# Weights applied before the down projection, block results scattered with adding DMAs into two accumulators: a WKV and mixture-of-experts kernel on one core

## The chip, the cores and the metric

One Trainium2 chip, one of its cores. The metric is device time in microseconds (us) of one launch. Times inside a profile count from the span's first instruction.

## The reference

`x` is 16 sequences of 128 tokens with 256 channels in f32, so 2048 tokens. Cut to what matters:

```python
x = x + wkv(layernorm(x), ctx)                      # a decayed running ratio along the tokens
xt = layernorm(x).reshape(2048, 256)
scores = softmax(xt @ Wg.T)                         # 16 experts in 4 groups
# the 2 groups with the highest maximum are kept, and of their experts the 4 with the highest scores
combine = zeros(2048, 16).at[token, topi].add(scores[token, topi])
h = silu(einsum('td,eid->eti', xt, W1)) * einsum('td,eid->eti', xt, W3)     # 176 inner channels
y = einsum('etd,te->td', einsum('eti,edi->etd', h, W2), combine)
z = (silu(xt @ Ws1.T) * (xt @ Ws3.T)) @ Ws2.T       # 2 shared experts' worth, for every token
x = x + y + z
```

## The kernel before

The first part runs the WKV recurrence for four groups of four sequences (DVE scans, with PE transposes and ACT exponentials around it), and between its steps the shared experts ("ffn" units, slots 0 and 1 of the weights). A list `order`, written by the generator `first_part`, gives every engine the same sequence of steps. Then come the softmax of the router's logits, the top-4 choice, and the lists: each token-expert pair is given a place in one of 79 blocks (`BLK`) of 128 rows, where a block belongs to one expert. Two one-hot matrices for each of 64 (choice, tile) pairs are multiplied on PE into `pk[7]`, and `rows()` on DVE turns the result into two tables of indices: `rows_in` (which token's row a place reads) and `rows_out` (where its result goes; an empty place has an index out of bounds and is skipped).

All loads and plain stores stand on the queue of SP, which is in order: the inputs of the four groups, the weights in five chunks (`load_weights`), and, after the weights, four stores of `xhat` (the normalised rows, the source of the later gathers), with the load of the last group's context, `load_ctx(3)`, behind the first of them. There is one `xhat` tile: ACT writes it for group g only when the store of group g-1 has landed (`xhat_stored`).

Then the block loop. For block i POOL gathers 128 rows of `xhat_rows` into one of four buffers `g_rows`, PE transposes them (`x_turn`), multiplies by the expert's W1 and W3, ACT applies silu, DVE multiplies the halves (L1097), PE transposes and multiplies by W2, ACT copies the result to one of four `y_rows`, and POOL scatters it to `pair_rows`, which has four rows for each token. POOL's queue alternates one gather and one scatter, and a gather runs 11 blocks ahead of the scatter beside it in the queue. Registers with each block's expert are read from `block_slot` by PE, four blocks at a time in the loop. `run_blocks` unrolls 8 blocks ahead of a loop of 17 rounds of 4.

In the last part SP loads `pair_rows` in 32 pieces of 256 KB (L410), DVE multiplies each of the four rows of a token by its weight `topv` and adds it to `base` (64 instructions, L1110), and SP stores `base` to the output in eight pieces (L413).

Of the kernel before, what the change touches and what calls it, by code (L numbers as in the profile page):

```python
# [32 lines left out]
LATE = 9  # L33
# [6 lines left out]
PAD = 100000.0  # L40
# [6 lines left out]
def xattn_moe_kernel(nc, x, ctx, decay, first, wg, w13, w2, out):  # L47
    xhat_dram = nc.dram_tensor("xhat_rows", [NT, C], F32, kind="Internal").ap()
    pair_dram = nc.dram_tensor("pair_rows", [TOP * NT, C], F32, kind="Internal").ap()
# [3 lines left out]
    pair_t = pair_dram.rearrange("(k j p) c -> p k j c", p=P, k=TOP)  # L53

    with ExitStack() as stack:
# [14 lines left out]
        z13, zw2 = LATE * 4 * I * 4, LATE * 2 * C * 4  # L70
# [70 lines left out]
        RING = 16  # L141
        t1 = [starts[1] - last13]
# [5 lines left out]
        kth = place("kth", [P, BW], F32, t1)  # L148
# [3 lines left out]
        listed = place("listed", [P, TOP, BW], F32, t3)  # L152
        filled = place("filled", [P, TOP, BW], F32, t3)
# [33 lines left out]
        pairs_in = place("pairs_in", [P, TOP, NB, C], F32, [here[0]])  # L187
# [14 lines left out]
        CHUNKS = [(0, 2), (2, 5), (5, SL - LATE), (SL - LATE, SL - LAST), (SL - LAST, SL)]  # L202
# [3 lines left out]
        pairs_loaded = [[sem(f"pairs_loaded{i}_{k}") for k in range(TOP)] for i in range(NB // 2)]  # L206
# [34 lines left out]
        gathered = [sem(f"gathered{i}") for i in range(4)]  # L241
# [127 lines left out]
        def _(sp):  # L369
# [41 lines left out]
            for n in range(NB // 2):  # L411
                sp.wait_ge(summed, 2 * n + 2)
# [4 lines left out]
        def _(pool):  # L417
# [12 lines left out]
            pool.memset(ones[:], 1.0).then_inc(consts_ready, 1)  # L430
            pool.iota(iota_row[:], [[1, P]], base=0, channel_multiplier=0,
# [50 lines left out]
            pool.wait_ge(xhat_stored, 16 * G)  # L482
            pool.wait_ge(rows_ready, 1)
# [280 lines left out]
        def _(dve):  # L764
# [7 lines left out]
            def after(n):  # L772
                dve.wait_ge(vstep, n)
# [378 lines left out]
```

## Time and profile before

| | |
|---|---|
| time, median of 3 runs | 445.57 us (445.21 to 447.65) |
| profiled execution, its own time | 446.15 us |
| its span, first to last instruction | 444.4 us |
| PE busy | 324.1 us (73%) |
| DVE busy | 209.3 us (47%) |
| POOL busy | 191.1 us (43%) |
| ACT busy | 160.0 us (36%) |
| DMA | 45.48 MB |

The span lies inside the execution's own time, 1.75 us shorter here. The busy shares are averages over stages that have different limits; PE's busy time counts pipelined matmuls. POOL's busy time in an indirect DMA is that of issuing it, not of moving its bytes.

### The profile page before, as it was taken

Reading aid. Unit: us, or ns where it says so; the run is one execution under the profiler, and the core shown is the slowest. Engines: PE = TensorE matmul, PEld = TensorE weight load, DVE = VectorE, ACT = ScalarE, POOL = GpSimd, SP = SyncE. Lnnn points to the kernel's source line nnn. Section 1 sums busy time; section 2 is a strip of 40 time slices with the busy share of each in tenths; the row PEclk is TensorE's granted clock in tenths of the full one; section 3 lists DMA queues with packets and bytes.
Section 4 is the critical chain, followed back from the end, with each engine's and each line's share of the span. In section 5 each row is a group of like instructions: output and inputs, shape, how many; then the busy total and the mean of one; then the engine's idle time right before and its main releaser. Section 6 shows DMA issues by size and latency. Waiting matters only on the chain.

```text
span 444.4 us, 6114 instructions
## 1 busy us (share of the span) xinstructions
PE 324.1 (73%) x1495; PEld 238.5 (54%) x1496; DVE 209.3 (47%) x583; ACT 160.0 (36%) x458; POOL 191.1 (43%) x230
## 2 busy tenths in 40 slices
PE   0111287498799486979999999999999999995000
PEld 0101165276577254545777777777777776774000
DVE  5259979499793889980111111111111111110796
ACT  1531445242435011121545454545555554443000
POOL 1121201100001005726677777777777777775000
PEclk9999999699999689755999999999999999998555
DMA  7710497400101000003232332333232323430899
GB/s 243 240 45 1 160 322 206 136 0 2 47 0 49 1 0 0 2 0 91 75 101 91 101 98 93 95 98 106 86 103 91 97 83 98 104 81 1 293 349 303
DMA packets 24928, 45.48 MB, mean 102 GB/s; under 512 B 4401, under 2 KB 18743, under 8 KB 24223
## 3 DMA queue, kind: packets, MB, share of 16 engines
q1 hardware_dynamic: 17327, 26.53, 18.7%
q0 software_dynamic: 7584, 18.76, 14.0%
q8 instruction: 6, 0.10, 0.1%
q14 instruction: 11, 0.09, 0.1%
HBM read 32.69 MB, written 14.55 MB: 106 GB/s over the span
## 4 chain that ended last, share of the span: by engine, by line
PE 44%; DVE 21%; issue 20%; POOL 7%; DMA 4%; ACT 1%; SPq 1%; POOLq 0%; DVEq 0%; ACTq 0%
PE bank L636 33%; PE bank L630 4%; PE bank L641 4%; DVE base L1110 3%; POOL g_rows L487 3%; DVE hot_q L1029 2%; DVE den L872 2%; DVE hot_blk L1032 2%; PE bank L690 2%; POOL pair_rows L498 2%; POOL rstd L454 2%; DMA g_rows<-xhat_rows,rows_in 1%; DMA pairs_in<-pair_rows 1%; DVE stats L813 1%; DMA wg_raw<-in_wg_dram 1%
## 5 line engine op out<-in xcount | busy, mean ns | idle before, releaser
L636 PE MATMUL bank<-w_raw,x_r 128*128 x316 | 109.0, 469 | 0.0
L1097 DVE TENSOR_TENSOR h<-h,bank 128x176 f32<-128x176 f32 x79 | 26.7, 338 | 171.4 <-ACT h L609 171.4
L487 POOL DMA_INDIRECT g_rows<-xhat_rows,rows_in x79 | 77.0, 974 | 35.1 <-issue 16.5
L498 POOL DMA_INDIRECT pair_rows<-y_rows,rows_out x79 | 79.7, 1009 | 26.3 <-issue 21.9
L636 PE MATMUL bank<-w_raw,h_r 88*128 x316 | 81.4, 379 | 0.1
L636 PEld LDWEIGHTS bank<-w_raw,h_r 88*128 88x128 f32 x316 | 59.6, 190 | 20.6 <-issue 0.5
L636 PEld LDWEIGHTS bank<-w_raw,x_r 128*128 128x128 f32 x316 | 55.0, 194 | 17.5 <-issue 1.0
L451 POOL TENSOR_SCALAR vpe<-mv 128x4 f32<-128x4 f32 x8 | 3.0, 376 | 116.3 <-DVE mv L817 116.3
L636 PE MATMUL bank<-w_raw,s_x 128*128 128x352 f32 x128 | 49.5, 514 | 1.6 <-DVE h L833 1.6
L609 ACT ACTIVATE h<-bank 128x176 f32<-128x176 f32 x79 | 25.1, 317 | 65.6 <-PE bank L636 65.6
L690 PE MATMUL bank<-w_raw,h_s 88*128 88x256 f32 x128 | 40.5, 448 | 10.7 <-DVE base L839 10.7
L641 PE MATMUL bank<-ident,h 128*88 128x128 f32 x222 | 44.0, 280 | 0.0
L615 ACT ACTIVATE h_r<-bank 88x256 f32<-88x256 f32 x79 | 30.0, 379 | 35.9 <-PE bank L641 35.9
L690 PEld LDWEIGHTS bank<-w_raw,h_s 88*128 88x128 f32 x128 | 28.0, 225 | 22.0 <-issue 12.7
L641 PEld LDWEIGHTS bank<-ident,h 128*88 128x88 f32 x222 | 28.2, 127 | 15.1 <-issue 2.1
L478 POOL TENSOR_SCALAR hot_blk<-iota_row,blkf,token 128x80 f16<-128x80 f16 x24 | 16.3, 691 | 38.2 <-DVEq L1016 35.1
L630 PE MATMUL bank<-ident,g_rows 128*128 128x128 f32 x158 | 31.4, 282 | 1.8 <-DMA g_rows<-xhat_rows,rows_in 1.7
L1110 DVE SCALAR_TENSOR_TENSOR base<-pairs_in,topv,base 128x256 f32<-128x256 f32 x64 | 25.8, 480 | 12.6 <-DMA pairs_in<-pair_rows 12.6
L602 ACT ACTIVATE x_r<-bank 128x256 f32<-128x256 f32 x79 | 29.9, 379 | 4.6 <-PE bank L630 4.6
L620 ACT ACTIVATE y_rows<-bank 128x256 f32<-128x256 f32 x79 | 29.4, 372 | 2.1 <-PE bank L636 1.0
L636 PEld LDWEIGHTS bank<-w_raw,s_x 128*128 128x128 f32 x128 | 24.4, 212 | 10.4 <-issue 2.5
L585 ACT ACTIVATE h_s<-bank 88x256 f32<-88x256 f32 x32 | 12.1, 378 | 42.2 <-PE bank L641 42.2
(136 smaller groups left out, 331.9 us busy)
## 6 DMA issues: line engine op xcount, KB each, us to landing
pairs_in<-pair_rows SPq DMA_DIRECT2D x32, 256.0 KB, 7.1
w_raw<-in_w_dram SPq DMA_DIRECT2D x3, 1056.0 KB
w_raw<-in_w_dram SPq DMA_DIRECT2D x1, 2112.0 KB
x_in<-in_x_dram SPq DMA_DIRECT2D x4, 512.0 KB, 5.0
v_in<-in_ctx_dram SPq DMA_DIRECT2D x4, 512.0 KB, 7.4
xhat_rows<-xhat SPq DMA_DIRECT2D x4, 512.0 KB, 2.9
out_dram<-base SPq DMA_DIRECT2D x8, 256.0 KB, 6.2
w_raw<-in_w_dram SPq DMA_DIRECT2D x2, 704.0 KB
```

Source lines behind the costliest of these rows:

```text
L487: pool.indirect_dma_start(g_rows[:, i % 4, :], None, xhat_dram, bass.IndirectOffsetOnAxis(ap=rows_in[:, i:i + 1].bitcast(U32), axis=0)).th ...
L498: pool.indirect_dma_start(pair_dram, bass.IndirectOffsetOnAxis(ap=rows_out[:, i:i + 1].bitcast(U32), axis=0), y_rows[:, i % 4, :], None, b ...
L602: act.activation(x_r[:, u % 2].rearrange("p c t -> p (c t)"), pk[u % 2][:, 0:2 * P], ACT.Copy).then_inc(FF["r", "xhi_ready"], 1)
L609: act.activation(h[:, u % 4], pk[4 + u % 2][:, 0:I], ACT.Silu).then_inc(FF["r", "silu_ready"], 1)
L615: act.activation(h_r[0:IH, u % 2].rearrange("p c t -> p (c t)"), HT[u % 2][0:IH, 0:2 * P], ACT.Copy).then_inc(FF["r", "hhi_ready"], 1)
L620: act.activation(y_rows[:, u % 4], YB[u % 2][:, 0:C], ACT.Copy).then_inc(y_staged, 1)
L630: t = pe.transpose(bank[:, c * P:(c + 1) * P], rows[:, c * P:(c + 1) * P], ident[:])
L636: m = pe.matmul(out_, left(c), right(c), start=(c == 0), stop=(c == 1))
L641: t = pe.transpose(bank[0:IH, c * P:(c + 1) * P], h[:, b, c * IH:(c + 1) * IH], ident[:])
L690: m = pe.matmul(pk[1][:, 0:C], h_s[0:IH, w % 2, c], w2_raw[0:IH, w % 2, c], start=(w % 2 == 0 and c == 0), stop=(w % 2 == 1 and c == 1))
L1097: dve.tensor_tensor(h[:, (u - 1) % 4], h[:, (u - 1) % 4], pk[4 + (u - 1) % 2][:, I:2 * I], ALU.mult).then_inc(FF["r", "h_ready"], 1)
L1110: i = dve.scalar_tensor_tensor(base[:, j], pairs_in[:, k, j], topv[:, j, k:k + 1], base[:, j], ALU.mult, ALU.add)
```

## The change

The weight of a token-expert pair is no longer applied at the end. DVE makes a table `comb` (token by expert, zero where not chosen) after the mask, SP stores it as 16 further columns of `xhat_rows`, so that a gathered row has 272 columns, and DVE's multiply in the block loop becomes one instruction with three factors, whose weight column is picked by the block's expert in a register. A scatter now adds to one of two accumulators `acc_rows` of 2048 + 128 rows (even and odd blocks), so that two rows for each token are left. The accumulators are first filled with zeros by SP; empty places go to 128 rows of their own; a scatter waits until the scatter before it on the same accumulator has landed. The gathers have eight buffers, run 12 blocks ahead, and a buffer is free after DVE's multiply, which reads the weight from it, in place of after PE's transposes. The loop has 8 rounds of 8 blocks. The tables need three fewer steps, since the choice's number k is not needed. In the last part 16 pieces are loaded and added by 16 DVE instructions.

```diff
-LATE = 9
+GR = 8
...
+ROW = C + E
...
-    xhat_dram = nc.dram_tensor("xhat_rows", [NT, C], F32, kind="Internal").ap()
-    pair_dram = nc.dram_tensor("pair_rows", [TOP * NT, C], F32, kind="Internal").ap()
+    xhat_dram = nc.dram_tensor("xhat_rows", [NT, ROW], F32, kind="Internal").ap()
+    acc_dram = [nc.dram_tensor(f"acc_rows{i}", [NT + P, C], F32, kind="Internal").ap() for i in range(2)]
...
             load_weights(4)
+            sp.wait_ge(zero_made, 1)
+            for a in acc_t:
+                sp.dma_start(a, zero[:].unsqueeze(1).broadcast_to([P, NB + 1, C])).then_inc(acc_cleared, 16)
             for g in range(G):
                 sp.wait_ge(xhat_ready, GB * (g + 1))
-                sp.dma_start(xhat_t[:, g * GB:(g + 1) * GB, :], xhat[:]).then_inc(xhat_stored, 16)
+                sp.dma_start(xhat_t[:, g * GB:(g + 1) * GB, 0:C], xhat[:]).then_inc(xhat_stored, 16)
                 if g == 0:
                     load_ctx(3)
+            sp.wait_ge(comb_ready, 1)
+            sp.dma_start(xhat_t[:, :, C:ROW], comb[:]).then_inc(comb_stored, 16)
...
             for n in range(NB // 2):
-                for k in range(TOP):
-                    sp.dma_start(pairs_in[:, k, 2 * n:2 * n + 2], pair_t[:, k, 2 * n:2 * n + 2]).then_inc(pairs_loaded[n][k], 16)
+                for k in range(2):
+                    sp.dma_start(acc_in[:, k, 2 * n:2 * n + 2], acc_t[k][:, 2 * n:2 * n + 2]).then_inc(acc_loaded[n][k], 16)
...
+            pool.wait_ge(comb_stored, 16)
+            pool.wait_ge(acc_cleared, 32)
             pool.wait_ge(rows_ready, 1)
...
             def gather(i):
-                need(pool, FF["r", "xT_ready"], i - 3)
-                pool.indirect_dma_start(g_rows[:, i % 4, :], None, xhat_dram,
+                need(pool, FF["r", "h_ready"], i - GR + 1)
+                pool.indirect_dma_start(g_rows[:, i % GR, :], None, xhat_dram,
...
-            AHEAD = 11
+            AHEAD = 12
...
                 pool.wait_ge(y_staged, i + 1)
-                pool.indirect_dma_start(pair_dram, bass.IndirectOffsetOnAxis(ap=rows_out[:, i:i + 1].bitcast(U32), axis=0),
-                                        y_rows[:, i % 4, :], None, bounds_check=TOP * NT - 1, oob_is_err=False
-                                        ).then_inc(scattered[i % 4], 16)
+                if i >= 2:
+                    pool.wait_ge(scattered[(i - 2) % 4], 16 * ((i - 2) // 4 + 1))
+                pool.indirect_dma_start(acc_dram[i % 2], bass.IndirectOffsetOnAxis(ap=rows_out[:, i:i + 1].bitcast(U32), axis=0),
+                                        y_rows[:, i % 4, :], None, compute_op=ALU.add).then_inc(scattered[i % 4], 16)
...
-        LEAD = 8
+        LEAD, UN = 8, GR
...
-            rounds = (BLK - 2 - LEAD) // 4
+            rounds = (BLK - 2 - LEAD) // UN
...
+                dve.wait_ge(mask_ready, 1)
+                dve.tensor_tensor(comb[:], mask_bf[:].rearrange("p (j e) -> p j e", e=E), score[:], ALU.mult).then_inc(comb_ready, 1)
...
             def rows():
...
-                n = step(dve.tensor_copy(listed[:].rearrange("p k b -> p (k b)"), pk[7][:, 0:TOP * BW]))
...
-                step(dve.tensor_scalar(filled[:], listed[:], 0.5, None, ALU.is_gt))
-                n = step(dve.tensor_reduce(tok[:], listed[:].rearrange("p k b -> p b k"), AX.X, ALU.add))
...
+                m = step(dve.tensor_copy(tok[:], pk[7][:, 0:BW]))
...
+            def head(m, i):
...
+                count = UN if m is not None else 1
+                if m is None and not 0 <= i - 1 < BLK:
+                    return
+                ap = block_slot[0:1, i - 1:i] if m is None else block_slot[0:1, ds(i - 1, count)]
+                _, got = nc.values_load_multi_w_load_instructions(
+                    ap, engines=(mybir.EngineType.DVE,), min_val=NS, max_val=SL - 1,
+                    skip_runtime_bounds_check_because="clamped when computed")
+                taken[:] = got
...
             def turn(i, u, has, m):
                 if has(1):
+                    slot = taken[0 if m is None else u - LEAD]
+                    weight = g_rows[:, (u - 1) % GR, C - NS:ROW][:, ds(slot, 1)]
                     dve.wait_ge(FF["r", "silu_ready"], i)
-                    dve.tensor_tensor(h[:, (u - 1) % 4], h[:, (u - 1) % 4], pk[4 + (u - 1) % 2][:, I:2 * I], ALU.mult
+                    dve.scalar_tensor_tensor(h[:, (u - 1) % 4], pk[4 + (u - 1) % 2][:, I:2 * I], weight, h[:, (u - 1) % 4],
+                                             ALU.mult, ALU.mult).then_inc(FF["r", "h_ready"], 1)
...
-                        i = dve.scalar_tensor_tensor(base[:, j], pairs_in[:, k, j], topv[:, j, k:k + 1], base[:, j],
...
+                dve.wait_ge(acc_loaded[n][0], 16)
+                m = step(dve.tensor_tensor(base[:, rows_], base[:, rows_], acc_in[:, 0, rows_], ALU.add))
+                dve.wait_ge(acc_loaded[n][1], 16)
+                after(m)
+                dve.tensor_tensor(base[:, rows_], base[:, rows_], acc_in[:, 1, rows_], ALU.add).then_inc(summed, 1)
```

First place: the queue of SP, where the last weights are followed by the first store of `xhat` and the last context (`v_in`), before:

```order
L382 DMA w_raw<-in_w_dram 128x2112
L383 DMA w_raw<-in_w_dram 88x1536
L402 DMA xhat_rows<-xhat 128x4x256 [waits xhat_ready]
L378 DMA v_in<-in_ctx_dram 128x1024 [waits ev_ready]
L402 DMA xhat_rows<-xhat 128x4x256 [waits xhat_ready] x3
```

and in the changed kernel (`acc_rows<-zero` are the two fills, 17 rows of 256 for each of 128 partitions):

```order
L384 DMA w_raw<-in_w_dram 128x2112
L385 DMA w_raw<-in_w_dram 88x1536
L404 DMA acc_rows<-zero 128x17x256 [waits zero_made]
L404 DMA acc_rows<-zero 128x17x256
L407 DMA xhat_rows<-xhat 128x4x256 [waits xhat_ready]
L380 DMA v_in<-in_ctx_dram 128x1024 [waits ev_ready]
L407 DMA xhat_rows<-xhat 128x4x256 [waits xhat_ready] x3
L411 DMA xhat_rows<-comb 128x16x16 [waits comb_ready]
```

The two fills have come between the weights and the first store of `xhat`, and the store of `comb` behind the last.

Second place: POOL's queue at the start of the block loop, before:

```order
L487 DMA g_rows<-xhat_rows,rows_in 128x256 [waits rows_ready,xhat_stored,s_h13_ready]
L487 DMA g_rows<-xhat_rows,rows_in 128x256 x3
L487 DMA g_rows<-xhat_rows,rows_in 128x256 [waits r_xT_ready] x8
L498 DMA pair_rows<-y_rows,rows_out 8192x256 [waits y_staged]
L487 DMA g_rows<-xhat_rows,rows_in 128x256 [waits r_xT_ready]
L498 DMA pair_rows<-y_rows,rows_out 8192x256 [waits y_staged]
```

and in the changed kernel:

```order
L499 DMA g_rows<-xhat_rows,rows_in 128x272 [waits acc_cleared,comb_stored,rows_ready,xhat_stored,s_h13_ready]
L499 DMA g_rows<-xhat_rows,rows_in 128x272 x7
L499 DMA g_rows<-xhat_rows,rows_in 128x272 [waits r_h_ready] x5
L512 DMA acc_rows<-y_rows,rows_out 2176x256 [waits y_staged]
L499 DMA g_rows<-xhat_rows,rows_in 128x272 [waits r_h_ready]
L512 DMA acc_rows<-y_rows,rows_out 2176x256 [waits y_staged]
L499 DMA g_rows<-xhat_rows,rows_in 128x272 [waits r_h_ready]
L512 DMA acc_rows<-y_rows,rows_out 2176x256 [waits scattered0,y_staged]
```

The gathers wait for DVE's multiply in place of PE's transposes, 13 instead of 12 stand ahead of the first scatter, and from the third scatter on each waits for the landing of an earlier one.

Third place: DVE's queue where the tables of indices are made, from the last one-hot matrix on, before:

```order
L1038 COPY listed<-bank 128x320 [waits hot_used]
L1040 TENSOR_SCALAR filled<-listed 128x320 [waits vstep]
L1041 TENSOR_REDUCE tok<-listed 128x80
L1044 SCALAR_TENSOR_TENSOR kth<-filled 128x80 [waits vstep]
L1045 TENSOR_SCALAR empty<-tok 128x80
L1046 TENSOR_SCALAR rows_f<-tok 128x80
L1048 CAST rows_in<-rows_f 128x80 [waits vstep]
L1050 SCALAR_TENSOR_TENSOR kth<-filled,kth 128x80 [waits vstep]
L1052 SCALAR_TENSOR_TENSOR kth<-kth,tok 128x80 [waits vstep]
L1054 SCALAR_TENSOR_TENSOR kth<-kth,empty 128x80 [waits vstep]
L1056 CAST rows_out<-kth 128x80 [waits vstep]
```

and in the changed kernel, with the first two multiplies of the block loop behind it:

```order
L1053 COPY tok<-bank 128x80 [waits hot_used]
L1055 TENSOR_SCALAR rows_f<-tok 128x80 [waits vstep]
L1056 TENSOR_SCALAR empty<-tok,dump 128x80
L1058 CAST rows_in<-rows_f 128x80 [waits vstep]
L1060 SCALAR_TENSOR_TENSOR empty<-tok,empty 128x80 [waits vstep]
L1062 CAST rows_out<-empty 128x80 [waits vstep]
L852 SCALAR_TENSOR_TENSOR base<-bank,base 128x256 [waits vstep,s_y_ready]
L852 SCALAR_TENSOR_TENSOR base<-bank,base 128x256 [waits s_y_ready]
L1108 TENSOR_LOAD block_slot
L1118 ISA [waits r_silu_ready]
L1118 SCALAR_TENSOR_TENSOR h<-bank,g_rows,h 128x176
```

Eleven instructions have become six, and each multiply outside the loop has a register load (`TENSOR_LOAD`) ahead of it.

## Rows read from the trace of the kernel before

**Rows 1.** Stages: busy us of PE, PEld, DVE, ACT, POOL; clock, DMA share, GB/s.

```profile
55.00:70.00 15.00, 12.26 (x52) 9.10 (x52) 12.47 (x21) 7.17 (x18) 1.66 (x4) 1.00 1.03 307
70.00:82.00 12.00, 5.63 (x28) 4.19 (x28) 7.59 (x18) 3.68 (x8) 1.70 (x4) 0.94 0.69 199
82.00:200.00 118.00, 94.27 (x433) 67.02 (x434) 100.38 (x321) 33.18 (x87) 20.34 (x33) 0.85 0.04 15
...
220.00:372.00 152.00, 152.00 (x734) 115.60 (x733) 20.62 (x61) 76.08 (x244) 116.33 (x118) 1.00 0.30 95
...
412.00:444.40 32.40, 0.00 (x0) 0.00 (x0) 25.84 (x64) 0.00 (x0) 0.00 (x0) 0.50 0.99 324
```

**Rows 2.** Timeline, all engines, 75 to 84 us: start, us, instruction, idle before.

```profile
75.25 0.66 DVE L880 TENSOR_TENSOR base<-bank,x_in 128x512 f32<-128x512 f32 x1
...
82.15 2.07 ACT L535 ACTIVATE xhat<-base,shift,rstd 128x256 f32<-128x256 f32 x4 [6.62 <-DMA xhat_rows<-xhat]
83.37 0.69 DVE L849 TENSOR_TENSOR ev<-ek,v_in 128x512 f32<-128x512 f32 x1 [5.60 <-issue]
```

**Rows 3.** Timeline of SP's queue: issue start, us to issue.

```profile
56.40 0.38 SPq L402 DMA_DIRECT2D xhat_rows<-xhat  x1
56.83 0.51 SPq L378 DMA_DIRECT2D v_in<-in_ctx_dram  x1
...
410.95 20.65 SPq L410 DMA_DIRECT2D pairs_in<-pair_rows  x32
```

**Rows 4.** DMA issues of 55 to 82 us: count, KB, us to landing.

```profile
xhat_rows<-xhat SPq DMA_DIRECT2D x1, 512.0 KB, 25.7
v_in<-in_ctx_dram SPq DMA_DIRECT2D x1, 512.0 KB, 26.5
```

**Rows 5.** Timeline of PE in the block loop, transposes of gathered rows.

```profile
368.14 0.38 PE L630 MATMUL bank<-ident,g_rows 128*128 128x128 f32 x2
370.63 0.38 PE L630 MATMUL bank<-ident,g_rows 128*128 128x128 f32 x2
...
376.71 0.43 PE L630 MATMUL bank<-ident,g_rows 128*128 128x128 f32 x2 [0.77 <-DMA g_rows<-xhat_rows,rows_in]
```

**Rows 6.** Timeline of POOL: first scatter, a pair in the loop, the last scatters.

```profile
218.18 1.02 POOL L498 DMA_INDIRECT pair_rows<-y_rows,rows_out  x1 [0.30 <-issue]
...
352.00 0.97 POOL L487 DMA_INDIRECT g_rows<-xhat_rows,rows_in  x1 [0.30 <-issue]
353.28 1.01 POOL L498 DMA_INDIRECT pair_rows<-y_rows,rows_out  x1 [0.30 <-issue]
354.60 0.97 POOL L487 DMA_INDIRECT g_rows<-xhat_rows,rows_in  x1 [0.30 <-issue]
...
403.57 0.98 POOL L498 DMA_INDIRECT pair_rows<-y_rows,rows_out  x1 [1.29 <-ACT y_rows L620]
...
408.72 0.98 POOL L498 DMA_INDIRECT pair_rows<-y_rows,rows_out  x1 [0.31 <-issue]
```

**Rows 7.** DMA queues of the page: packets, MB, share of 16 engines' span.

```profile
q1 hardware_dynamic: 17327, 26.53, 18.7%
```

**Rows 8.** Timeline of DVE: an elementwise step of 256 columns; first and last table step.

```profile
167.07 0.42 DVE L995 TENSOR_TENSOR cmp_gt<-cmp_gt,total 128x256 f32<-128x256 f32 x1
...
195.55 0.49 DVE L1038 COPY listed<-bank 128x320 f32<-128x320 f32 x1 [0.34 <-PE bank L715]
...
197.19 0.20 DVE L1045 TENSOR_SCALAR empty<-tok 128x80 f32<-128x80 f32 x1
...
198.47 0.20 DVE L1056 CAST rows_out<-kth 128x80 int32<-128x80 f32 x1
```

**Rows 9.** DMA issues of the page, POOL's: count, median us from issue to landing.

```profile
g_rows<-xhat_rows,rows_in POOLq DMA_INDIRECT x79, 2.8
pair_rows<-y_rows,rows_out POOLq DMA_INDIRECT x79, 2.5
```

**Rows 10.** Groups of the page: busy us, mean ns of one, idle before, releaser.

```profile
L1097 DVE TENSOR_TENSOR h<-h,bank 128x176 f32<-128x176 f32 x79 | 26.7, 338 | 171.4 <-ACT h L609 171.4
```

More of the change, by code:

```diff
@@ L39 @@
 EPS = 1e-5
-PAD = 100000.0
+ROW = C + E
 def ds(start, size):
@@ L141, in xattn_moe_kernel @@
         RING = 16
+        zero = place("zero", [P, C], F32)
+        comb = place("comb", [P, NB, E], F32)
+        dump = place("dump", [P, 1], F32)
+        assert top[0] <= nc.sbuf_usable_end, (top[0], nc.sbuf_usable_end)
         t1 = [starts[1] - last13]
@@ L185, in xattn_moe_kernel @@
         assert t1[0] <= starts[1] and t2[0] <= starts[2] and t3[0] <= starts[3] and t4[0] <= starts[4]
-        pairs_in = place("pairs_in", [P, TOP, NB, C], F32, [here[0]])
+        acc_in = place("acc_in", [P, 2, NB, C], F32, [here[0]])
         pk = [stack.enter_context(nc.psum_tensor(f"bank{i}", [P, 512], F32)) for i in range(8)]
@@ L205, in xattn_moe_kernel @@
         out_stored = sem("out_stored")
-        pairs_loaded = [[sem(f"pairs_loaded{i}_{k}") for k in range(TOP)] for i in range(NB // 2)]
+        acc_loaded = [[sem(f"acc_loaded{i}_{k}") for k in range(2)] for i in range(NB // 2)]
+        zero_made, acc_cleared, comb_ready, comb_stored = sem("zero_made"), sem("acc_cleared"), sem("comb_ready"), sem("comb_stored")
         consts_ready = sem("consts_ready")
@@ L239, in xattn_moe_kernel @@
         rows_ready = sem("rows_ready")
-        gathered = [sem(f"gathered{i}") for i in range(4)]
+        gathered = [sem(f"gathered{i}") for i in range(GR)]
         y_staged = sem("y_staged")
@@ L430, in _ @@
             pool.memset(ones[:], 1.0).then_inc(consts_ready, 1)
+            pool.memset(zero[:], 0.0).then_inc(zero_made, 1)
+            pool.iota(dump[:], [[0, 1]], base=NT + 1, channel_multiplier=1,
+                      allow_small_or_imprecise_dtypes=True).then_inc(consts_ready, 1)
             pool.iota(iota_row[:], [[1, P]], base=0, channel_multiplier=0,
@@ L521, in run_blocks @@
                 if head:
-                    head(m, 4 * m + LEAD)
-                for u in range(LEAD, LEAD + 4):
-                    turn(4 * m + u, u, lambda d: True, m)
-            for i in range(LEAD + 4 * rounds, END):
+                    head(m, UN * m + LEAD)
+                for u in range(LEAD, LEAD + UN):
+                    turn(UN * m + u, u, lambda d: True, m)
+            for i in range(LEAD + UN * rounds, END):
                 single(i)
@@ L721, in head @@
             def head(m, i):
-                count = 4 if m is not None else 1
+                count = UN if m is not None else 1
                 for stage, at in (("first", i), ("second", i - 4)):
@@ L1091, in _ @@
             add_z(NB - 1)
+            taken = []
+            def head(m, i):
+                count = UN if m is not None else 1
+                if m is None and not 0 <= i - 1 < BLK:
[5 more added lines that the diff above has]
+                taken[:] = got
@@ L1102, in _ @@
+            run_blocks(dve, turn, head)
             dve.wait_ge(z_added, NB)
-            last = {}
-            for n_ in range(NB // 2):
-                for k in range(TOP):
-                    dve.wait_ge(pairs_loaded[n_][k], 16)
-                    for j in (2 * n_, 2 * n_ + 1):
-                        if k:
-                            after(last[j])
-                        i = dve.scalar_tensor_tensor(base[:, j], pairs_in[:, k, j], topv[:, j, k:k + 1], base[:, j],
-                                                     ALU.mult, ALU.add)
-                        if k == TOP - 1:
-                            i.then_inc(summed, 1)
-                        else:
-                            last[j] = step(i)
+            for n in range(NB // 2):
+                rows_ = slice(2 * n, 2 * n + 2)
+                dve.wait_ge(acc_loaded[n][0], 16)
+                m = step(dve.tensor_tensor(base[:, rows_], base[:, rows_], acc_in[:, 0, rows_], ALU.add))
+                dve.wait_ge(acc_loaded[n][1], 16)
+                after(m)
+                dve.tensor_tensor(base[:, rows_], base[:, rows_], acc_in[:, 1, rows_], ALU.add).then_inc(summed, 1)
```

56 lines of the change are left out of this document (22 added, 34 removed).

## The prediction

> **What bounds the kernel now.** I read the table of stages first, then SP's queue, then the two engines that set the block loop, then the last part. The stages have different limits [rows 1]. From 55 to 70 us the DMA engines are full (share 1.03, 307 GB/s). From 70 to 82 us they are at 0.69, DVE at 7.59 of 12 us and PE at 5.63: most of the core waits. The waits of that place say for what [rows 2]: ACT stands 6.62 us until the store of `xhat` has landed, and DVE stands 5.60 us until 83.37. The releaser named there is "issue", that is none; but the instruction reads `v_in`, and the load of the last context was issued at 56.83 us [rows 3] and took 26.5 us to land [rows 4]: 83.3 us, just ahead of 83.37. The store of `xhat`, issued at 56.40, took 25.7: 82.1, just ahead of ACT's 82.15. Both stand behind the weights in SP's queue. So SP's DMA queue sets the time here.
>
> From 82 to 200 us DVE is busy 100.4 of 118 us [rows 1] and everything follows it; nothing in that stretch hangs on a fixed time, so a delay at 82 us is handed on whole.
>
> In the block loop PE is full (152.0 of 152 us) and takes 370.63 - 368.14 = 2.49 us a block [rows 5]. POOL is nearly as full: a pair of gather and scatter takes 354.60 - 352.00 = 2.60 us, which is 0.97 + 0.30 + 1.01 + 0.30 [rows 6]. POOL is slower by about 0.1 us a block, and at 376.71 PE waits for a gather for the first time in the loop [rows 5]. From the first scatter at 218.18 to the end of the last at 408.72 + 0.98 = 409.7 POOL issues 79 scatters and 67 gathers: 79 x 1.31 + 67 x 1.27 = 188.6 of 191.5 us. So POOL's price for a scatter counts 79 times.
>
> The last part is DMA: from 412 us the engines are at 0.99 and move 324 GB/s [rows 1], 8.39 MB of pair rows and 2.10 MB of output.
>
> **The change part by part.**
>
> *Zero fill.* 2 x 17 x 128 rows of 1 KB are 4.46 MB, put into SP's queue ahead of the `xhat` store and the context that are late already. SP's packets moved 26.53 MB in 18.7% of 16 x 444.4 us [rows 7], 319 GB/s for the 16 engines; 4.46 MB take 14.0 us. At the slowest stretch of full engines, 307 GB/s, it is 14.5; at the 324 GB/s of the last part 13.8; if the engines that are free from 70 us (0.69 means some 5 of 16) took much of it early, perhaps 11. I take **+14.0** (11 to 15): ACT's `xhat` then starts at 96 us and DVE's multiply at 97.4.
>
> The Trainium skill (Advanced Engine Details and Errata, Clock Domains) gives 42 to 43 ns for an unobstructed descriptor of 1 KiB; with 272 rows for each engine that is an estimate of 11.6 us, and the sum would be 2.4 us lower. SP's packets here took 51 ns per KiB by the queue's row, so I keep 14.0.
>
> *`comb`.* One DVE step of 128x256: **+0.4** [rows 8]. Its store has the time until the first gather, about 38 us, to land; were that cover gone, it would cost a landing, 3 us by POOL's rows [rows 9].
>
> *Tables.* From 195.55 to 198.67 us there are eleven steps [rows 8]. Six remain, five of them of 0.20 to 0.24 us, in a chain of copy, `rows_f`, `empty`, add, cast: about 1.2 us. **-1.9**.
>
> *DVE in the loop.* The multiply with three factors and the register load ahead of it have 171.4 / 79 = 2.2 us of idle time before each [rows 10]; 0. If a load took longer than that, the excess would count for each block outside the loop. PE reads as many registers as before, eight at a time; it shows no gap for it now: 0.
>
> *Gathers.* Issued 12 ahead with eight buffers, a gather is released at DVE's multiply 8 blocks ahead of its own, 6 turns or 15 us before PE needs it (now 4 turns, 10 us); with 2.8 us to land [rows 9] PE no longer waits. That is worth nothing while POOL issues the last scatter as late: 0. The longer rows are moved at a DMA share of 0.30 [rows 1]: 0.
>
> *The adding scatter on POOL* is the price that no row has. Below: it loses its bounds check and costs what a gather does, 0.97, so -0.04 x 79 = -3. Above: it must read a row besides writing one, at most a gather and a scatter, 0.97 + 1.01 = 1.98, so +77. It is nearest to the scatter itself: the same 128 rows and indices. The check is what one small thing more per row costs, about 0.04; I allow 0.10 for the read of the old row over the gather's 0.97, so 1.07, 0.06 above 1.01: 79 x 0.06 = **+4.7**.
>
> *Its landing and the new wait.* A scatter lands in 2.5 us, a gather in 2.8 [rows 9]. An add lies between 2.5 and their sum, 5.3; I take the middle, 3.8 (3.9 rounded down). The wait is for the scatter two before, two pairs or 5.2 us earlier: hidden in the loop at 3.8, +0.1 us a block at 5.3 (+4 to +8). What stands behind the waiting scatter on POOL are the next gathers, which PE needs 15 us later, and ACT's `y_rows`. At the end there are no gathers between: five scatters, from 403.57 to 408.72 one each 1.3 us [rows 6], come at 3.8 / 2 = 1.9 instead, 4 x 0.6 = 2.4, and the last lands 1.3 later: **+3.7** (0 to 8).
>
> *Last part.* SP's issue of the loads starts at 410.95 [rows 3], the span ends at 444.4: 33.4 us, of which 1.05 are ahead of full engines. 4.19 + 2.10 = 6.29 MB at 324 GB/s take 19.4: 20.5 us. SP issues 24 DMAs at 20.65 / 32 = 0.65: 15.5 us, not the limit. DVE has 16 steps of 0.66 [rows 2], 10.6 us, which follow the loads. **-13.0** (-12 to -14.5).
>
> Sum: 14.0 + 0.4 - 1.9 + 4.7 + 3.7 - 13.0 = +7.9, a span of 452.3. Outside the span lie 1.75 us: 454.05 for a run such as the profiled one, and the median of the runs shown was 0.6 lower: **453.5 us**.
>
> **The rivals.**
>
> *A, the forecast:* the adding scatter costs POOL 1.01 to 1.17 us. Terms +0 to +12.6 in place of +4.7: 448 to 461. For it: the scatter's own 1.01 and its small scatter of values.
>
> *B, the add is free:* 0.97 on POOL and the landing stays 2.5. 14.0 + 0.4 - 1.9 - 3 + 0 - 13.0 = -3.5, or about 0 if only the landing grows: 441.5 to 447.5. For it: blocks at the end, where no row is written, take 0.98 [rows 6] against 1.01, so POOL's price hardly hangs on what is done with a row.
>
> *C, the add is dear:* POOL is the bound, and each 0.1 us over 1.17 costs 7.9 us. 1.2 to 1.98 gives 461 to 525; the landing at over 5.3 us would do the same by way of the new wait. PE would then show waits and a lower clock in a loop where it is now full. Against it: nothing but the nearness of the scatter.
>
> *D, the other side:* the zero fill is no delay, because its writes run beside the weights. Then the first part ends as now and the sum is 7.9 - 14.0 = -6.1: 439.5. The place is SP's queue from the weights to 82 us, the price 14 us, and it decides below a delay of 6 us. For it: the engines are at 0.69 from 70 us on. Against it: the `xhat` store, 0.5 MB, was issued into the same state and landed with the last weights.
>
> The Trainium skill (DMA: Bandwidth & Descriptors, Queues, rings and completion order) says that one sequencer's DMAs stand on one ring of each engine and are consumed in ring order. The 25.7 us of the store agree; by that rule D has little room.
>
> **How the numbers follow.** Chances: A 0.45, B 0.23, C 0.20, D 0.12. Half a per cent, 2.2 us, is about what a measurement of this kernel can tell from no change: 443.3 to 447.8. Faster: D 0.11 and the lower end of B 0.04, 0.15. Same: the rest of B and a little of A and D, 0.20. Slower: 0.65. The range takes in A, nearly all of B, and C up to a scatter of about 1.4 us (79 x 0.33 more than A's): 440 to 478, about 0.8. A's own range is 448 to 461.
>
> **What would show it.** The `xhat` store's landing at about 40 us instead of 25.7 and ACT's and DVE's waits ending at 96 and 97 us show the zero fill. The mean duration of the scatter on POOL says A, B or C at once (1.07, 0.97, over 1.17); the landing of `acc_rows` should be about 3.8 us, with waits for it only among the last scatters. The last part should take 20.5 us from the first load's issue. I am wrong if the weights and zeros overlap, if POOL waits for landings all through the loop, or if DVE's register loads show as waits of PE for `h`.

## The result, and the profile after

The changed kernel takes 491.1 us (median of 4 runs, 489.61 to 492.53) against 445.39 for the kernel before (444.99 to 447.65): a ratio of 1.1014, 95% interval 1.0963 to 1.1066. The profiled execution spans 488.7 us, 44.3 more than the 444.4 of before. The forecast was 453.5 us, from a span of 452.3, and its range ended at 478: the sign was right, the size was not.

The table of stages of the changed kernel (busy us of PE, PEld, DVE, ACT, POOL; granted clock, DMA share, GB/s) says in which stretches it went:

```profile
55.00:70.00 15.00, 11.33 (x52) 8.46 (x52) 12.99 (x21) 7.70 (x19) 1.67 (x4) 1.00 1.03 320
70.00:82.00 12.00, 7.32 (x28) 5.18 (x28) 6.95 (x18) 3.03 (x7) 1.71 (x4) 0.86 0.77 238
82.00:100.00 18.00, 5.39 (x14) 3.36 (x15) 6.00 (x9) 3.35 (x9) 0.00 (x0) 0.53 0.68 240
228.00:380.00 152.00, 137.09 (x612) 96.30 (x611) 20.06 (x50) 58.83 (x201) 122.76 (x97) 0.98 0.55 85
470.00:488.70 18.70, 0.00 (x0) 0.00 (x0) 10.79 (x16) 0.00 (x0) 0.00 (x0) 0.50 0.98 327
```

The third of these stretches, in the kernel before:

```profile
82.00:100.00 18.00, 15.95 (x70) 11.66 (x71) 15.96 (x27) 8.36 (x21) 0.00 (x0) 0.76 0.10 34
```

From 82 to 100 us PE is now busy for 5.39 us and DVE for 6.00, where before both were busy for 16 of the 18 us; the other stretches stand beside [rows 1]. In a stretch of the block loop of the same length, 152 us, PE executed 612 matmuls and not 734, so the loop runs at 612 / 734 = 83% of its old rate; POOL counts 97 instructions there instead of 118, but is busy longer (122.76 us instead of 116.33). The last part is still bound by DMA (0.98, 327 GB/s), only shorter.

Why the loop is slow stands in POOL's timeline (start, us, instruction, idle before), which answers to [rows 6]: the first scatter, a pair in the loop, and the last scatters.

```profile
226.48 1.64 POOL L512 DMA_INDIRECT acc_rows<-y_rows,rows_out  x1 [0.30 <-issue]
...
301.76 0.99 POOL L499 DMA_INDIRECT g_rows<-xhat_rows,rows_in  x1 [0.30 <-DVE h L1118]
303.06 1.59 POOL L512 DMA_INDIRECT acc_rows<-y_rows,rows_out  x1 [0.31 <-issue]
304.95 0.99 POOL L499 DMA_INDIRECT g_rows<-xhat_rows,rows_in  x1 [0.30 <-issue]
...
437.19 1.59 POOL L512 DMA_INDIRECT acc_rows<-y_rows,rows_out  x1 [0.45 <-issue]
...
462.08 1.55 POOL L512 DMA_INDIRECT acc_rows<-y_rows,rows_out  x1 [0.71 <-DMA acc_rows<-y_rows,rows_out]
464.20 1.57 POOL L512 DMA_INDIRECT acc_rows<-y_rows,rows_out  x1 [0.57 <-issue]
```

A pair now takes 304.95 - 301.76 = 3.19 us, against 2.60. The gather costs what it did; the scatter costs 1.59 instead of 1.01. POOL's gap between two instructions is the same 0.30, whatever releaser is named: POOL waits for nothing and is the bound. The groups of the page (busy us, mean ns of one, idle before) say the same for all 79, and show who waits in turn:

```profile
L512 POOL DMA_INDIRECT acc_rows<-y_rows,rows_out x79 | 125.2, 1585 | 28.9 <-issue 21.1
L1118 DVE SCALAR_TENSOR_TENSOR h<-bank,g_rows,h 128x176 f32<-128x176 f32 x79 | 31.7, 401 | 204.2 <-ACT h L622 204.2
L649 PE MATMUL bank<-w_raw,h_r 88*128 x316 | 88.7, 404 | 14.6 <-ACT y_rows L633 14.0
L633 ACT ACTIVATE y_rows<-bank 128x256 f32<-128x256 f32 x79 | 30.2, 382 | 127.4 <-DMA acc_rows<-y_rows,rows_out 125.5
```

The last row is one to read with care. ACT waits 125.5 us for landings, and the chain of work that ended last puts 21% of the span down to them, as if the landing were the bound. But ACT waits for the scatter of four blocks earlier, and it waits because POOL, which issues the scatters, is behind; four pairs are 4 x 3.19 = 12.8 us, and a landing takes 3.8. The experiment with four accumulators, below, bears on this: it takes the new wait for a landing away, and the pair stays as it is.

The zero fill stands in SP's queue (issue start, us to issue), beside [rows 3], and in the two waits of [rows 2]:

```profile
52.55 27.52 SPq L404 DMA_DIRECT2D acc_rows<-zero  x2
80.11 5.69 SPq L407 DMA_DIRECT2D xhat_rows<-xhat  x1
85.84 1.47 SPq L380 DMA_DIRECT2D v_in<-in_ctx_dram  x1
```

```profile
92.74 2.07 ACT L548 ACTIVATE xhat<-base,shift,rstd 128x256 f32<-128x256 f32 x4 [16.18 <-DMA xhat_rows<-xhat]
93.93 0.69 DVE L862 TENSOR_TENSOR ev<-ek,v_in 128x512 f32<-128x512 f32 x1 [16.81 <-issue]
```

SP needed 27.52 us to issue the two fills. The store of `xhat`, issued at 56.40 us before, was issued at 80.11 and landed 12.6 us later; ACT starts at 92.74 instead of 82.15, DVE at 93.93 instead of 83.37: +10.6 us.

The sum: the first scatter comes 226.48 - 218.18 = 8.3 us later; the 66 intervals from there to the 67th scatter take 437.19 - 226.48 = 210.7 us, where before, with the 67th at 389.65, they took 171.5: +39.2; the last 12 intervals, with one gather among them before and none now, take 464.20 - 437.19 = 27.0 instead of 408.72 - 389.65 = 19.1: +7.9; from the last scatter to the first load's issue 3.9 instead of 2.2, +1.6; and from there to the end 20.6 instead of 33.4, -12.8. Together +44.3.

### The profile page after: what moved, and what is told of

Its sections match the earlier page's. It is cut to its first block, busy times and chain, and to the rows that moved or that the text cites. A ratio compares the mean times of both kernels' runs of the same rounds, so it can differ in the third digit from the quotient of the medians.

```text
span 488.7 us, 5983 instructions
## 1 busy us (share of the span) xinstructions
PE 344.2 (70%) x1495; PEld 239.5 (49%) x1496; DVE 197.9 (41%) x532; ACT 154.5 (32%) x458; POOL 237.9 (49%) x232
## 4 chain that ended last, share of the span: by engine, by line
DMA 24%; issue 23%; DVE 18%; PE 18%; POOL 12%; ACT 3%; SPq 1%; ACTq 0%; DVEq 0%; POOLq 0%
DMA acc_rows<-y_rows,rows_out 21%; PE bank L649 11%; POOL g_rows L499 7%; DVE hot_q L1044 2%; PE bank L703 2%; POOL acc_rows L512 2%; DVE h L1118 2%; DVE hot_blk L1047 2%; PE bank L643 2%; POOL rstd L464 2%; ACT h L622 1%; DVE den L885 1%; PE bank L654 1%; DMA acc_in<-acc_rows 1%; ACT y_rows L633 1%
## 5 line engine op out<-in xcount | busy, mean ns | idle before, releaser
L512 POOL DMA_INDIRECT acc_rows<-y_rows,rows_out x79 | 125.2, 1585 | 28.9 <-issue 21.1
L1118 DVE SCALAR_TENSOR_TENSOR h<-bank,g_rows,h 128x176 f32<-128x176 f32 x79 | 31.7, 401 | 204.2 <-ACT h L622 204.2
L649 PE MATMUL bank<-w_raw,x_r 128*128 x316 | 112.9, 481 | 0.0
L649 PE MATMUL bank<-w_raw,h_r 88*128 x316 | 88.7, 404 | 14.6 <-ACT y_rows L633 14.0
L499 POOL DMA_INDIRECT g_rows<-xhat_rows,rows_in x79 | 78.1, 988 | 32.2 <-DVE h L1118 15.5
L633 ACT ACTIVATE y_rows<-bank 128x256 f32<-128x256 f32 x79 | 30.2, 382 | 127.4 <-DMA acc_rows<-y_rows,rows_out 125.5
L649 PEld LDWEIGHTS bank<-w_raw,x_r 128*128 128x128 f32 x316 | 56.3, 199 | 18.7 <-issue 2.5
L649 PE MATMUL bank<-w_raw,s_x 128*128 128x352 f32 x128 | 50.7, 524 | 1.8 <-DVE h L846 1.8
L703 PE MATMUL bank<-w_raw,h_s 88*128 88x256 f32 x128 | 39.4, 438 | 9.3 <-DVE base L852 9.2
L622 ACT ACTIVATE h<-bank 128x176 f32<-128x176 f32 x79 | 24.7, 313 | 17.3 <-PE bank L649 16.5
L885 DVE RECIPROCAL den<-den 128x512 f32<-128x512 f32 x8 | 26.7, 3341 | 0.0
L643 PEld LDWEIGHTS bank<-ident,g_rows 128*128 128x128 f32 x158 | 19.7, 146 | 13.9 <-issue 11.6
```

Source lines behind the costliest of these rows:

```text
L499: pool.indirect_dma_start(g_rows[:, i % GR, :], None, xhat_dram, bass.IndirectOffsetOnAxis(ap=rows_in[:, i:i + 1].bitcast(U32), axis=0)).t ...
L512: pool.indirect_dma_start(acc_dram[i % 2], bass.IndirectOffsetOnAxis(ap=rows_out[:, i:i + 1].bitcast(U32), axis=0), y_rows[:, i % 4, :], N ...
L622: act.activation(h[:, u % 4], pk[4 + u % 2][:, 0:I], ACT.Silu).then_inc(FF["r", "silu_ready"], 1)
L633: act.activation(y_rows[:, u % 4], YB[u % 2][:, 0:C], ACT.Copy).then_inc(y_staged, 1)
L643: t = pe.transpose(bank[:, c * P:(c + 1) * P], rows[:, c * P:(c + 1) * P], ident[:])
L649: m = pe.matmul(out_, left(c), right(c), start=(c == 0), stop=(c == 1))
```

## The experiments

The theory was that the add makes POOL's issue of a scatter dearer, that this alone is the loss in the loop, and that the fill adds about 10 us. Its rivals: the new wait for an earlier scatter's landing, the gating's weight and longer rows, or the doubled traffic in the loop.

**The add taken out of the changed kernel.** The scatters write in place of adding (the additions are left out); fill, waits, gating and last part stay.

```
-    y_rows[:, i % 4, :], None, compute_op=ALU.add).then_inc(...)
+    y_rows[:, i % 4, :], None).then_inc(...)
```

> The changed kernel with its scatters plain in place of adding (the additions are left out, so a row of an accumulator holds the last of its results); the wait for the scatter before, the zero fill, the 272 columns, DVE's weight and the last part stay. Theory: POOL's price for issuing an adding scatter (1.59 us against 1.01) is the whole loss of the block loop, so a scatter is back at 0.97 to 1.01, a pair of gather and scatter at 2.55 to 2.60 us in place of 3.19, and the time is 491 - 79 x 0.58 - about 4 at the end of the loop = 441 (438 to 446). Rival 1, the new wait and the longer landing set the pace: the wait is still there, and only the landing is shorter; if the wait binds, the pair stays over 2.9 us and the time over 465. Rival 2, the wider gathers, DVE's register loads or the gathers' wait for DVE set the pace: the pair stays at 3.2 us and the time at 485 to 491.

Measured: 442.29 us (440.52 to 443.87), ratio to the kernel before 0.9939 (0.9916 to 0.9962), span 438.6. POOL's timeline:

```profile
226.42 0.97 POOL L499 DMA_INDIRECT g_rows<-xhat_rows,rows_in  x1 [0.30 <-DVE h L1118]
227.70 1.00 POOL L512 DMA_INDIRECT acc_rows<-y_rows,rows_out  x1 [0.30 <-issue]
229.01 0.97 POOL L499 DMA_INDIRECT g_rows<-xhat_rows,rows_in  x1 [0.31 <-issue]
```

A pair is back at 2.59 us, and one word in the call takes 48.8 us out of the kernel. The gating's weight, the longer rows and the eight buffers are all still there, so they cost the loop nothing. The waits on earlier scatters are there too, but a plain scatter lands sooner (2.4 us in this run, 3.8 in the changed kernel), so this run alone doesn't clear them; the next one and the one with four accumulators do.

**The add put into the kernel before.** Its own scatters, into its own pair rows, add to zeros. The fill of the pair rows is issued late, behind the second store of `xhat`, and two regions are made smaller to leave room for the zeros.

```
+                if g == 2:
+                    sp.wait_ge(zero_made, 1)
+                    sp.dma_start(pair_dram.rearrange("(j p) c -> p j c", p=P), zero[:]...).then_inc(acc_cleared, 16)
...
-    y_rows[:, i % 4, :], None, bounds_check=TOP * NT - 1, oob_is_err=False
+    y_rows[:, i % 4, :], None, bounds_check=TOP * NT - 1, oob_is_err=False,
+    compute_op=ALU.add
```

> The kernel before with nothing but the adding form on its scatters: four pair rows for each token, the bounds check, the four gather buffers and the last part as before, no wait for an earlier scatter; the pair rows are filled with zeros after the third store of the normalised rows, where nothing waits for it. Theory: the scatter takes about 1.6 us on POOL, a pair 3.2, and the time is 445 + 79 x 0.58 = 491 (484 to 497). Rival 1 (wait): no new wait is there, so the pair stays near 2.6 to 2.7 us and the time at 445 to 455. Rival 2 (other parts of the change): 445.

Measured: 488.07 us (486.49 to 489.64), ratio 1.0977 (1.0917 to 1.1038). The page's group of the scatters:

```profile
L506 POOL DMA_INDIRECT pair_rows<-y_rows,rows_out x79 | 125.2, 1585 | 24.1 <-issue 23.5
```

It is the same 1585 ns, with no wait on an earlier scatter in the program and with the bounds check in place. Added to one kernel or taken from the other, the add moves the time by 43 to 49 us; the larger number holds the wait for landings at the end of the loop as well, some 4.6 us by the experiment with four accumulators.

**The fill moved behind the second store of `xhat`,** in the changed kernel.

```
-            sp.wait_ge(zero_made, 1)
-            for a in acc_t:
-                sp.dma_start(a, zero[:]...).then_inc(acc_cleared, 16)
             for g in range(G):
                 ...
                     load_ctx(3)
+                if g == 2:
+                    (the same three lines)
```

> The changed kernel with the zero fill moved in SP's queue behind the second store of the normalised rows and the last context. Theory: the fill cost 10.6 us at the store of the normalised rows (ACT's start 92.7 against 82.15) and is hidden there, so ACT's second normalisation starts at 82, the block loop is as it was, and the time is 491.1 - 10.6 = 480.5 (479 to 482.5). Rival: what is gained ahead of the loop is lost again, as the fill now delays a later store of the normalised rows (it takes 14 us): then ACT waits for the third normalisation near 112 us and the time stays over 485.

Measured: 480.38 us (478.67 to 482.1), ratio 1.0807 (1.0758 to 1.0855). The wait is back in its old place, and near its old size [rows 2]:

```profile
82.08 2.07 ACT L549 ACTIVATE xhat<-base,shift,rstd 128x256 f32<-128x256 f32 x4 [5.82 <-DMA xhat_rows<-xhat]
```

The fill cost 491.1 - 480.4 = 10.7 us, by its place in the queue. In the late place the same bytes show no cost: the first scatter, at 215.88, comes 2.3 us sooner than before, of which the shorter tables give 1.5. SP's issue of the two fills is short there, too:

```profile
114.01 4.78 SPq L410 DMA_DIRECT2D acc_rows<-zero  x2
```

**Four accumulators in place of two,** with the late fill, so that a scatter waits for the one four before. Only two of the four are loaded, so half of the results is left out.

```
-                if i >= 2:
-                    pool.wait_ge(scattered[(i - 2) % 4], 16 * ((i - 2) // 4 + 1))
-                pool.indirect_dma_start(acc_dram[i % 2], ...
+                if i >= 4:
+                    pool.wait_ge(scattered[i % 4], 16 * (i // 4))
+                pool.indirect_dma_start(acc_dram[i % 4], ...
```

> The same with four accumulators in place of two, filled at the same late place; a scatter waits for the one four before, for which ACT's staging has waited already, so the new wait is gone. The last part still loads two accumulators, so half of the results are left out of the output. Theory (POOL's price): the loop's pair stays at 3.19 us; only the last dozen scatters, one each 2.25 us where POOL alone would take 1.89, can come closer: 476 to 481, at most 4.5 below the run with the fill late. Rival 1 (the wait sets the pace): the pair falls towards 2.6 us and the time towards 445, in any case below 465.

Measured: 475.78 us (474.79 to 478.07), ratio 1.0711 (1.0663 to 1.0759). POOL's timeline, in the loop and at its end:

```profile
300.59 0.99 POOL L500 DMA_INDIRECT g_rows<-xhat_rows,rows_in  x1 [0.30 <-DVE h L1119]
301.88 1.59 POOL L513 DMA_INDIRECT acc_rows<-y_rows,rows_out  x1 [0.30 <-issue]
303.78 0.99 POOL L500 DMA_INDIRECT g_rows<-xhat_rows,rows_in  x1 [0.31 <-DVE h L1119]
```

```profile
444.76 1.55 POOL L513 DMA_INDIRECT acc_rows<-y_rows,rows_out  x1 [0.30 <-DMA acc_rows<-y_rows,rows_out]
446.62 1.55 POOL L513 DMA_INDIRECT acc_rows<-y_rows,rows_out  x1 [0.30 <-issue]
448.48 1.57 POOL L513 DMA_INDIRECT acc_rows<-y_rows,rows_out  x1 [0.30 <-issue]
```

In the loop nothing changed, so no landing binds it. At the end the scatters come one each 1.86 us, which is their own 1.55 and the gap; with two accumulators they came one each 2.25 on the mean. The wait on the landing thus costs 480.4 - 475.8 = 4.6 us, and only where no gathers stand between the scatters. That is just below the 476 that was the lower end expected.

**What POOL pays for.** Two kernels in which the form of the scatter alternates. In the first, blocks by turns add 128 rows, add 64, write 128, write 64; in the second they carry 512 bytes of each row and by turns add and write.

```
# the forms of the first kernel; the calls are left out
+                if i % 4 == 0:    # 128 rows, add
+                elif i % 4 == 1:  # rows_out[0:64], y_rows[0:64], add
+                elif i % 4 == 2:  # 128 rows, plain
+                else:             # 64 rows, plain
```

> The changed kernel, with the form of the scatter varied by block: block number modulo 4 is 0: adding, 128 rows; 1: adding, 64 rows; 2: plain, 128 rows; 3: plain, 64 rows. Half of the rows is left out in the blocks of 64, and the additions are left out in the plain ones. What is read is POOL's time for each form. If POOL pays for each row (or descriptor): adding 128 about 1.58 us, adding 64 half of it and a fixed part, 0.8 to 1.0; plain 128 0.99, plain 64 0.5 to 0.7; the surcharge of the add is 0.6 at 128 rows and 0.3 at 64. If the add has a fixed surcharge for each instruction: adding 64 is 0.6 above plain 64, as at 128 rows.

> The changed kernel, with scatters that carry half of the columns of each row (128 rows of 512 bytes) into two tensors of that width, by turns adding and plain; the results of the blocks don't reach the output. If POOL pays by row, whatever the bytes: adding 1.58 us, plain 0.99, as with 1 KB. If it pays for bytes (or for a transfer that it waits for): adding about 0.8 to 1.2, plain 0.5 to 0.8.

One execution each: 464.43 and 466.99 us. POOL's groups (shapes apart) of the first, and of the second:

```profile
L518 POOL DMA_INDIRECT acc_rows<-y_rows,rows_out x20 | 32.6, 1629 | 8.7 <-DMA acc_rows<-y_rows,rows_out 4.3 <-ACT y_rows L646 3.5 <-issue 0.9
L521 POOL DMA_INDIRECT acc_rows<-y_rows,rows_out x20 | 29.0, 1452 | 6.1 <-issue 5.8 <-ACT y_rows L646 0.3
L524 POOL DMA_INDIRECT acc_rows<-y_rows,rows_out x20 | 19.8, 990 | 8.7 <-issue 5.2 <-ACT y_rows L646 2.5 <-DMA acc_rows<-y_rows,rows_out 1.1
L526 POOL DMA_INDIRECT acc_rows<-y_rows,rows_out x19 | 17.4, 915 | 5.8 <-DMA acc_rows<-y_rows,rows_out 3.7 <-issue 1.8 <-ACT y_rows L646 0.3
```

```profile
L519 POOL DMA_INDIRECT half_rows<-y_rows,rows_out x40 | 64.3, 1607 | 17.4 <-DMA half_rows<-y_rows,rows_out 11.0 <-ACT y_rows L643 4.5 <-issue 1.8
L522 POOL DMA_INDIRECT half_rows<-y_rows,rows_out x39 | 38.5, 987 | 11.9 <-issue 11.9
```

Adding costs 1629 - 990 = 639 ns more at 128 rows and 1452 - 915 = 537 more at 64: halving the rows takes off 16% of the surcharge. Part even of that is the order of the forms. The adding scatter of 128 rows always follows a plain one here and takes 1629 ns; where it follows another adding one, as in the changed kernel, it takes 1585, and the surcharge is 595, a tenth more than at 64 rows. Halving the bytes takes off nothing (1607 and 987). So a price by row, one of the two cases put ahead of the run, did not come: most of the price, with the add or without, belongs to the instruction. Per row an adding scatter would then be cheaper with more rows in one instruction; these kernels carry the 128 of a block in each, and more were not tried.

Nor does the doubled traffic explain POOL's time: half the bytes cost as much, and the first adding scatter of the changed kernel, at 226.48 with no other ahead of it, already takes 1.64 us. What GpSimd does in the additional 0.6 us no run shows.

**SP's order in the kernel before.** The prediction found DVE and ACT waiting at 82 us for transfers that stand behind weights; so the weights were moved behind them.

```
-            load_weights(2)
-            load_weights(3)
-            load_weights(4)
             for g in range(G):
                 ...
                     load_ctx(3)
+                    load_weights(2)
+                    load_weights(3)
+                    load_weights(4)
```

> The kernel before, with one edit: the loads of the last three groups of weights are moved in SP's queue behind the first store of xhat and the load of the last context. Theory (SP's queue is served in order, and in the kernel before the store and the context wait behind the weights): both land a few us after their issue, ACT's wait of 6.62 us and DVE's of 5.60 at 82 us go, everything behind moves up by about 6 us, and the weights still land long before the block loop: 439 us, 438 to 441. Rival (the weights, now later, hold up the other three stores of xhat or the first experts as much as they did the first store): the wait moves to a later store or to PE's first use of the weights, 444 to 446.

Measured: 443.72 us (441.93 to 445.7, 12 runs), ratio 0.9974 (0.9949 to 0.9999): the same, or faster by 0.3% at the edge of what the runs can tell, and not the 1.3% expected. ACT's and DVE's timelines:

```profile
79.32 2.07 ACT L535 ACTIVATE xhat<-base,shift,rstd 128x256 f32<-128x256 f32 x4 [3.50 <-POOL shift L461]
```

```profile
76.29 0.66 DVE L849 TENSOR_TENSOR ev<-ek,v_in 128x512 f32<-128x512 f32 x1
...
81.62 0.34 DVE L830 SCALAR_TENSOR_TENSOR h<-h,bank 128x176 f32<-128x176 f32 x1 [2.73 <-ACT h L580]
```

DVE's multiply comes 7.1 us earlier than the 83.37 of before [rows 2], and the waits for DMA are gone. But ACT now stands 3.50 us until POOL has the `shift` of this group, and so starts only 2.8 us sooner than before; DVE stands 2.73 us behind ACT, and the first scatter, at 215.81, is only 218.18 - 215.81 = 2.4 us earlier. Under the wait for the queue lay a second limit, some 2 to 3 us lower. A delay at 82 us was handed on nearly whole, as the fill shows; an advance was not.

**The saving of the last part without the add.** If price and fill are all that was lost, a kernel that halves the last loads in another way should keep the gain: weights in the gating as in the changed kernel, four pair rows per token as before, in 16-bit floats (the block results are rounded to them), summed by TensorE, with SP's order of the run above.

```
+    pair_dram = nc.dram_tensor("pair_rows", [TOP * NT, C], F16, kind="Internal").ap()
+    pair_t = pair_dram.rearrange("(k p j) c -> p k j c", p=P, k=TOP)
...
-            pool.iota(token_1[:], [[P, NB]], base=1, channel_multiplier=1,
+            pool.iota(token_1[:], [[1, NB]], base=1, channel_multiplier=NB,
...
+            for n in range(NB // 2):
+                pe.wait_ge(pairs_loaded[n], 16)
+                for k in range(TOP):
+                    m = pe.matmul(pk[n][:, 0:2 * C], ident_h[:], pairs_in[:, k, 2 * n:2 * n + 2]...,
+                                  start=(k == 0), stop=(k == TOP - 1))
+                m.then_inc(added, 1)
```

> A kernel that takes the last part's saving without adding DMAs: weights in the gating as in the changed kernel, no zero fill, and four pair rows per token as in the kernel before, but in 16-bit floats (half the bytes; the block results are rounded to them), scattered plainly with the bounds check; TensorE adds the four in PSUM with an identity matrix, DVE adds the sum to base. Tokens are numbered so that two 512-byte rows of a pair load are neighbours; SP's order is that of the run in which the weights follow the context. The last part reads 4.19 MB and writes 2.10, as the changed kernel's does. If POOL's price of the adding scatter and the fill are all that the change lost: a plain scatter of about 1.0 us and a pair of 2.55 to 2.6, the last part 20.5 to 22 us from the first load's issue, 432 us, 429 to 436. If the changed last part, the weight in the gating or the longer gathered rows cost something that the slow loop hid: above 438. If the last part is not bound by bytes (512-byte rows move slower, or TensorE's sums set the end): last part of 25 us or more, 436 to 440.

Measured: 429.79 us (429.0 to 430.97), ratio 0.9667 (0.961 to 0.9725), span 427.9: the fastest of all. The page's group of its scatters, and SP's queue of its last part:

```profile
L505 POOL DMA_INDIRECT pair_rows<-y_rows,rows_out x79 | 79.6, 1008 | 26.3 <-issue 21.8
```

```profile
407.60 7.34 SPq L416 DMA_DIRECT2D pairs_in<-pair_rows  x8
414.98 9.35 SPq L419 DMA_DIRECT2D out_dram<-base  x8
```

The scatter is at 1008 ns, and from the first load's issue to the end it takes 427.9 - 407.6 = 20.3 us, as the changed kernel's 20.6, with the same bytes in another form. That is 13.1 of the 16.5 us by which the span is shorter than before; the rest lies ahead of the last part. So the saving of the last part is one of bytes, and was to be had without the add.

## Why the prediction missed

*What bounds the kernel now* was right: POOL's price for a scatter counts, fully in the 66 intervals of the loop and in part in the last 12.

*The adding scatter on POOL* is the step that failed. It took 1.07 us, on the ground that the operation is nearest to the plain scatter and that a read of the old row is one small thing more per row. It measured 1.585: 79 x (1.585 - 1.009) = +45.5 us in place of +4.7. The time rose by a little less than that on this account, 39.2 us in the loop and, by the spacing of 1.86 us with four accumulators, about 3.3 among the last 12 intervals, as POOL was not the bound all through those before. The surcharge is not a little more per row but 0.54 to 0.64 us, most of it for the instruction. The two bounds, 0.97 and 1.98, did hold it, a little above their middle; choosing a value near the lower one was the mistake, and with it the chance of 0.20 for rival C, whose mechanism this is: POOL the bound, and PE with waits at a granted clock of 0.98 where it was 1.00. (The 461 that the prediction gives as C's lower end is the time at 1.17 us; at 1.2 its own sum gives 463.8.) Halfway between the bounds, 1.475, would have given 79 x 0.466 = +36.8 and, with the other terms as they were, a span of 484.4.

*Zero fill*: +14.0 taken, 10.6 in the rows and 10.7 in the experiment. The place and the two waits were right; 14.0 assumed that its bytes move only after all the others and at 319 GB/s. But the DMA engines that were free from 70 us on took part (238 GB/s there instead of 199, and 320 instead of 307 in the stretch ahead), and from 82 to 93 us they moved 342 GB/s. By an estimate from these figures 0.7 MB more than before were moved up to 82 us, and the other 3.8 MB take 11 us. The prediction gave 11 for the first of these reasons. The Trainium skill (Advanced Engine Details and Errata, Clock Domains) had led to an estimate of 11.6 us, which was nearer than 14.0. That it came nearer is partly luck: the 342 GB/s are 48 ns for 1 KiB on each of 16 engines, with other transfers beside, and the early bytes made up for it. The prediction looked for the delay in the landing of the `xhat` store, 40 us in place of 25.7. The landing fell to 12.6; it was the issue that came late, as SP was held for 27.5 us while it issued the fill.

*`comb`* and *tables*: right, by the timeline of DVE in the changed kernel, which answers to [rows 8]: +0.42, and, with six steps in place of eleven, 207.38 - 206.22 = 1.16 us instead of 3.12. With the fill that makes 9.1 us; the first scatter came 8.3 later, and where the other 0.8 went is not shown.

```profile
169.85 0.42 DVE L972 TENSOR_TENSOR comb<-mask_bf,score 128x256 f32<-128x256 bf16 x1
...
206.22 0.24 DVE L1053 COPY tok<-bank 128x80 f32<-128x80 f32 x1 [0.34 <-PE bank L728]
...
207.18 0.20 DVE L1062 CAST rows_out<-empty 128x80 int32<-128x80 f32 x1
```

*DVE in the loop* and *gathers*: 0, right; with the add taken out PE is full in the loop at 2.59 us a block.

*Its landing and the new wait*: the landing is 3.8 us as predicted (2.5 before, [rows 9]), and hidden in the loop. That the value was met is luck: it was the middle of two bounds, with no row that spoke for the middle. The page's issues (count, KB, us to landing) and the trace's for POOL:

```profile
acc_rows<-zero SPq DMA_DIRECT2D x2, 2176.0 KB, 35.5
acc_rows<-y_rows,rows_out POOLq DMA_INDIRECT x79, 3.8
```

The end of the loop, +3.7 taken, measured +7.9 and +1.6, above the 8 that it allowed at most. The prediction made 4 intervals longer, to 1.9; in the runs the mean of all 12 went from 1.6 to 2.25. By the experiment with four accumulators 4.6 of the 7.9 are the wait, and the other 3.3 the add's price. The Trainium skill (DMA: Bandwidth & Descriptors, Rules for kernel authors) says that an accumulate reads its destination and writes it later, so that another write in between is lost, and to wait for the earlier DMA's semaphore; no run here shows such a loss. So the wait was spread over more accumulators, and leaving it out with accumulators that are shared was not tried.

*Last part*: -13.0 taken, -12.8 measured, with 20.5 and 20.6 us from the first load's issue.

Of the rivals, D was wrong: the fill is a delay. B is close to what the kernel without the add shows, with a scatter of 0.99 us, a landing of 2.4 and 442.3 us, within its 441.5 to 447.5; but that the time fits is partly luck, as with a fill of 10.7 in place of 14.0 B's sum would be 438.8.

## What to carry to other kernels

Where an operation that the trace does not show runs once for each turn of a loop, on the engine that sets that loop's pace, its price is the forecast: take the bounds at their word, don't put the value near one of them without a row that says so, and let the range reach both. A transfer that nobody needs yet costs by its place in a queue: the same 4.5 MB of zeros cost 10.7 us ahead of a store that was late, and nothing that shows behind the store after it. Look first for another way to the same saving, here fewer bytes per row instead of fewer rows.

## What the runs showed of the hardware that was not expected

- An indirect scatter that adds holds GpSimd 1.585 us for 128 rows of 1 KB, where the plain one takes 1.01. In the kernels with alternating forms the surcharge is 0.64 us at 128 rows, 0.54 at 64, and 0.62 at 128 rows of 512 bytes; an adding scatter that follows a plain one took 1.63 us and one that follows an adding one 1.585. The packets of POOL's queue, which holds the gathers too, double, with the same bytes, in the changed kernel against its twin without the add. The rows are those of the queues of the changed kernel, and of the one without the add (packets, MB, share of 16 engines' span):

```profile
q0 software_dynamic: 15168, 21.37, 28.4%
```

```profile
q0 software_dynamic: 7584, 21.37, 16.3%
```

- A plain indirect scatter of 64 rows takes 915 ns of GpSimd against 990 for 128: nearly all of it is a price per instruction.
- SP was held for 27.5 us while it issued two fills of 2.2 MB behind the weights, and 5.69 us for the store after them; behind the second store of `xhat`, at 114 us, the same two fills took 4.78. What in the queue holds it stays open.
